# A decoder layer on eight cores: convolution weights in two transfers, ScalarE's detour later, B/C pieces on GpSimd, router steps inside later blocks' values

### What does this kernel compute?

```python
xs, res = split(x @ W_in)
u = silu(causal_conv(xs, conv_k) + conv_b)          # 4 taps, two groups of 128 channels
dbc = u @ W_x;  dt_raw, B, C = split(dbc)           # 64, 16, 16 columns
delta = clip(softplus(dt_raw @ W_dt + b_dt), 0.001, 0.1)
h_t = exp(delta_t * A) * h_{t-1} + delta_t * u_t * B_t
y_t = sum_n(h_t * C_t) + u_t * D
x = layernorm(x + (y * silu(res)) @ W_out)
x = layernorm(x + cross_attention(x, ctx, mask))    # 16 heads of 8
x = layernorm(ffn(x))    # router weights; q, k, v mixed over 8 experts; attention; mixture of 8 experts
```

### Which lines change?

It touches every engine's program. The transfer of the convolution weights is issued in two column halves, the second behind x's second half. TensorE projects the first half's gate before the convolution, convolves group by group, and transposes and projects the second half's input afterwards. VectorE's mask pieces go to GpSimd; ScalarE applies Silu to the first gate at once. The detour goes from unit 2 to unit 4, and the second half's split of B and C goes to GpSimd. The residual is added by TensorE with an identity product into the same bank; the context values are copied by ScalarE and multiplied by GpSimd. In the blocks of the cross-attention, three steps are placed between the two strips of a block's values.

```diff
 # SyncE
-sp.dma_start(conv_k[:], conv_k_in).then_inc(ld["conv"], 16)
+sp.dma_start(conv_k[:, :, 0:P], conv_k_in[:, :, 0:P]).then_inc(ld["conv"], 16)
 sp.dma_start(small[:], a["small"]).then_inc(ld["conv"], 16)
 sp.dma_start(x[:, 1], halves_in(1)).then_inc(ld["x1"], 16)
+sp.dma_start(conv_k[:, :, P:DI], conv_k_in[:, :, P:DI]).then_inc(ld["conv1"], 16)
 # TensorE, start
-warm_up(26)
+warm_up(32)
 x_transposes_in(0)
 ...
 project_in(0, 0, xs_bank(0), "xs_psum0")
-x_transposes_in(1)
+project_in(0, 1, z_bank(0), "z_psum")
 pe.wait_ge(ld["conv"], 32)
-convolve(0)
-project_in(1, 0, xs_bank(1), "xs_psum0")
+convolve(0, [0])
+pe.wait_ge(ld["conv1"], 16)
+convolve(0, [1])
+x_transposes_in(1)
 project_dbc(0)
 gate_columns()
 project_dt(0)
 ...
-project_in(0, 1, z_bank(0), "z_psum")
+project_in(1, 0, xs_bank(1), "xs_psum0")
 spread_b(0)
 spread_c(0)
+spread_b(1)
 # TensorE, units
-if u == 0:
+if u == 2:
     project_dbc(1)
-if u == 1:
+if u == 3:
     project_dt(1)
 # TensorE, project_out(hf): ahead of the wait for g_ready
+for k in range(KH):
+    pe.matmul(ps[:, out_bank(hf), P * k:P * k + P], ident, x[:, hf, k, :], start=(k == 0), stop=False, ...)
 pe.wait_ge(s["g_ready"], hf + 1)
 # TensorE, blocks of the cross-attention and first keys
-x_values(0)
-x1_transposes(1)
+x_values(0, between=lambda: x1_transposes(1))
+x_query(1)
 x_transposes(1)
-x_query(1)
 ...
-x_values(2)
-logits(0)
+x_values(2, between=lambda: logits(0))
 x_back(2)
 x_transposes(3)
-x_values(3)
-x_back(3)
-weights_t(0)
+x_values(3, between=lambda: weights_t(0))
 spread_weights(0)
+x_back(3)
+fill("weigh0", IDLE)
+keys(0)
 spread_weights(1)
-fill("weigh0", IDLE)
-keys_values(0)
+values(0)
 spread_weights(2)
+keys(1)
 n_transposes(1)
-keys(1)
+values(1)
 spread_weights(3)
 logits(1)
-values(1)
 # VectorE
-x_take(1)            # ahead of sim_sq
-link(dve...)         # six mask operations, now mask_pieces() on GpSimd ahead of its first product
+x_take(1)            # ahead of take_dt(0)
 # VectorE, units
-if u == 3:
+if u == 4:
     cap(1)
-if u == 4:
-    take_bc(1)
 # VectorE, mixer_residual(hf)
-link(dve.tensor_tensor(got, x[:, hf].rearrange("p k c -> p (k c)"), got, ALU.add))
 # VectorE, behind the loop
 gated(1)
-context_values()
 ...
+weigh(0)
 x_finish(3)
-weigh(0)
 # ScalarE
+act.preload_act_table_set("silu_and_others")
+gate_branch(0)       # Silu from PSUM, at the start
 ...
-if u == 2:
+if u == 4:
     second_half()    # Silu table, conv_out(1), gate, dbc copied whole to dbc_sb, exp table
+    act.wait_ge(s["scan_done"], 4)
+    carry_out(3)
     dt_exp(1)
 ...
 x_take(3)
+weights_take(0)
 out_take(3)
-weights_take(0)
 # GpSimd
+def second_bc():     # four chained operations of 32 x 256: copy, subtract, copy, subtract
+    ...
 for u in range(UNITS):
     products(u)
     if u == 3:
+        second_bc()
+    if u == 4:
         pool.tensor_tensor(r_dt[:, 1], e_dt[:, 1], r_dt[:, 1], ALU.subtract)...
-    if u == 5:
+    if u == 4:
         pool.tensor_tensor(log_dt[:, 1], log_dt[:, 1], r_dt[:, 1], ALU.add)...
+    if u == PAIRS + 6:
+        context_values()
```

More of the change, by code:

```diff
@@ L168, in decoder_layer @@
         uT = sb("uT", [P, HALVES, HV, TH])
-        dt_raw = sb("dt_raw", [DTR, HALVES, TH])
+        dt_raw = sb("dt_raw", [DTR, TH])
+        dbc_sb = sb("dbc_sb", [96, TH])
+        bc_rest = sb("bc_rest", [64, TH])
+        dt_rows = [dt_raw[:], dbc_sb[0:DTR, :]]
         bc_parts = sb("bc_parts", [96, HALVES, TH], BF16)
@@ L219, in decoder_layer @@
         nrm = sb("nrm", [P, HALVES, KH, C])
+        v_rep = nrm[:].rearrange("p a k c -> p (a k c)")[:, 0:3 * P]
         nT = sb("nT", [P, T])
@@ L284, in z_bank @@
         def z_bank(hf):
-            return (1, 3)[hf]
+            return 3
         def conv_bank(hf, g):
@@ L329, in decoder_layer @@
         N2T, LOGITS2, IDLE = 7, 6, 0
-        ld = {n: sem("ld_" + n) for n in ("x0", "x1", "win", "conv", "small", "wout", "ctx", "masks", "own", "qkv", "o", "moe")}
+        ld = {n: sem("ld_" + n) for n in ("x0", "x1", "win", "conv", "conv1", "small", "wout", "ctx", "masks", "own", "qkv", "o", "moe")}
         s = {n: sem(n) for n in (
-            "xT_psum", "xT_ready", "xs_psum0", "xs_ready", "z_psum", "z_ready", "silu_ready", "conv_psum", "u_ready", "dbc_psum",
-            "dtraw_ready", "bc_ready", "wdt_psum", "e_ready", "ecap_ready", "w_ready", "back_ready", "logsum_ready", "log_ready",
+            "xT_psum", "xT_ready", "xs_psum0", "xs_ready", "z_psum", "z_ready", "conv_psum", "u_ready", "dbc_psum",
+            "dtraw_ready", "bc_ready", "parts_done", "wdt_psum", "e_ready", "ecap_ready", "w_ready", "back_ready", "logsum_ready", "log_ready",
             "delta_psum", "delta_ready", "fills_ready", "warm_ready", "sel_ready", "diag_ready", "nega_ready", "third_ready", "b_psum", "c_psum",
             "dbu_done", "seeded", "first_ready", "carried_ready", "decay_ready", "scan_done", "carry_done", "crep_ready", "prod_done", "sum_done", "g_ready",
-            "wout_psum", "dve_chain", "var_ready", "rstd_ready", "resid_ready", "x1_ready", "x1T_psum", "x1T_ready", "q_psum", "qT_ready",
-            "ctxT_psum", "ctxT_ready", "kv_psum", "kv_ready", "vrep_psum", "kdiag_ready", "vdiag_ready", "vone_ready",
+            "wout_psum", "dve_chain", "pool_chain", "var_ready", "rstd_ready", "resid_ready", "x1_ready", "x1T_psum", "x1T_ready", "q_psum", "qT_ready",
+            "ctxT_psum", "ctxT_ready", "kv_psum", "kv_ready", "vrep_psum", "vrep_ready", "kdiag_ready", "vdiag_ready", "vone_ready",
             "masks_ready", "masksmall_ready", "xs_psum", "xmax_ready", "xsub_done", "xexp_done", "xpT_psum", "xpT_ready",
@@ L360, in _ @@
             sp.dma_start(w_in[:], a["L0_attn_W_in"]).then_inc(ld["win"], 16)
-            sp.dma_start(conv_k[:], a["L0_attn_conv_k"].rearrange("k i o -> i k o")).then_inc(ld["conv"], 16)
+            sp.dma_start(conv_k[:, :, 0:P], a["L0_attn_conv_k"].rearrange("k i o -> i k o")[:, :, 0:P]).then_inc(ld["conv"], 16)
             sp.dma_start(small[:], a["small"]).then_inc(ld["conv"], 16)
             sp.dma_start(x[:, 1], halves_in(1)).then_inc(ld["x1"], 16)
+            sp.dma_start(conv_k[:, :, P:DI], a["L0_attn_conv_k"].rearrange("k i o -> i k o")[:, :, P:DI]).then_inc(ld["conv1"], 16)
             sp.dma_start(w_x[:], a["L0_attn_W_x"].rearrange("(h p) n -> p h n", p=P)).then_inc(ld["small"], 16)
@@ L445, in project_dt @@
                     pe.wait_ge(s["u_ready"], HV * HALVES)
+                else:
+                    pe.wait_ge(s["z_ready"], 1)
                 for h in range(HV):
-                    mm = pe.matmul(ps[:, dt_bank(hf, h), TH * hf * h:TH * hf * h + TH], w_dt[:, P * h:P * h + P], dt_raw[:, hf, :],
+                    mm = pe.matmul(ps[:, dt_bank(hf, h), TH * hf * h:TH * hf * h + TH], w_dt[:, P * h:P * h + P], dt_rows[hf],
                                    start=True, stop=True)
@@ L548, in project_out @@
                 pe.wait_ge(ld["wout"], 16)
-                pe.wait_ge(s["g_ready"], hf + 1)
                 if hf:
-                    pe.wait_ge(s["vdiag_ready"], 1)
+                    pe.wait_ge(s["vrep_ready"], 1)
                 else:
@@ L556, in project_out @@
                 for k in range(KH):
+                    pe.matmul(ps[:, out_bank(hf), P * k:P * k + P], ident, x[:, hf, k, :], start=(k == 0), stop=False,
+                              skip_group_check=True)
+                pe.wait_ge(s["g_ready"], hf + 1)
+                for k in range(KH):
                     for h in range(HV):
                         mm = pe.matmul(ps[:, out_bank(hf), P * k:P * k + P], gT[:, h, P * k:P * k + P], w_out[:, h, :],
-                                       start=(h == 0), stop=(h == HV - 1))
+                                       start=False, stop=(h == HV - 1), skip_group_check=True)
                 mm.then_inc(s["wout_psum"], 1)
@@ L574, in _ @@
             pe.wait_ge(s["sel_ready"], 1)
-            project_in(0, 1, z_bank(0), "z_psum")
+            project_in(1, 0, xs_bank(1), "xs_psum0")
             spread_b(0)
             spread_c(0)
+            spread_b(1)
             pe.wait_ge(s["e_ready"], HV)
             project_in(1, 1, z_bank(1), "z_psum")
-            pe.wait_ge(s["z_ready"], 1)
-            spread_b(1)
             context_t()
@@ L653, in x_transposes, with x_values @@
                 tr.then_inc(s["xpT_psum"], 1)
-            def x_values(i):
+            def x_values(i, between=None):
                 if i:
@@ L688, in x_values @@
                                   xpT[i % 2][0:2 * REST, 8 + pair, :], start=False, stop=True, skip_group_check=True)
+                if between:
+                    between()
                 strips_of(1).then_inc(s["xav_psum"], 1)
@@ L756, in _ @@
             n_transposes(0)
-            x_values(2)
-            logits(0)
+            x_values(2, between=lambda: logits(0))
             x_back(2)
             x_transposes(3)
-            x_values(3)
-            x_back(3)
-            fill("parts0", IDLE)
```

(70 more changed lines are left out.)

### What did one profiled run look like?

One profiled execution on the slowest core, in us unless ns is written; L12 is line 12 of the kernel. 1 busy time (PEld: TensorE's weight loads), 2 busy tenths in 40 slices (PEclk: granted clock), 3 DMA queues, 4 the chain that ended last, 5 costly groups with the idle time before them and its releaser, 6 DMA issues.

```text
span 174.3 us, 2327 instructions; the slowest of 8 cores (170.0 to 174.3 us)
## 1 busy us (share of the span) xinstructions
PE 129.5 (74%) x793; PEld 83.9 (48%) x799; DVE 121.8 (70%) x222; ACT 73.8 (42%) x165; POOL 68.2 (39%) x65
## 2 busy tenths in 40 slices
PE   6449992699755776587767777769679979999960
PEld 6348681335222222254322364447357958876640
DVE  0239799939999998999999990995562666025373
ACT  0005889788851965555511245355302022160310
POOL 1027205996929466653865110062051630000331
PEclk9978999569999789999999999999956999999996
DMA  2998970000000000000000000000000000000000
GB/s 48 266 260 230 246 190 5 0 0 2 2 0 0 0 0 0 0 0 4 2 0 0 0 4 0 0 2 4 0 0 6 0 0 0 4 0 0 0 0 17
DMA packets 9518, 5.62 MB, mean 32 GB/s; under 512 B 840, under 2 KB 9173, under 8 KB 9506
## 3 DMA queue, kind: packets, MB, share of 16 engines
q1 hardware_dynamic: 9506, 5.47, 12.2%
HBM read 5.40 MB, written 0.07 MB: 31 GB/s over the span
## 4 chain that ended last, share of the span: by engine, by line
DVE 35%; PE 30%; issue 12%; ACT 10%; POOL 5%; DMA 4%; SPq 1%; DVEq 1%; POOLq 0%; ACTq 0%
DVE states L1056 13%; DVE ps L1030 7%; DMA x<-in_x 4%; PE ps L787 4%; PE ps L797 3%; PE ps L428 3%; ACT decay L1427 3%; PE ps L677 2%; PE ps L778 2%; PE ps L438 2%; PE ps L649 2%; POOL soft L1638 1%; DVE xs_max L1152 1%; PE ps L891 1%; PE ps L523 1%
## 5 line engine op out<-in xcount | busy, mean ns | idle before, releaser
L523 PE MATMUL ps<-prod,const 128*128 128x512 f32 x60 | 32.2, 663 | 3.2 <-POOL prod L1638 3.1
L1638 POOL TENSOR_TENSOR prod<-states,c_rep 128x1024 f32<-128x1024 f32 x10 | 23.7, 2371 | 17.1 <-DVE states L1056 15.4
L1056 DVE TENSOR_TENSOR_SCAN states<-decay,ps 128x1024 f32<-128x1024 f32 x11 | 25.1, 2286 | 4.0 <-ACT carry L1439 2.8
L1649 POOL TENSOR_TENSOR rstd<-var_eps,minus_half 128x2 f32<-128x2 f32 (+1 forms) x6 | 3.9, 654 | 52.3 <-DVE var_eps L1089 52.3
L1030 DVE TENSOR_TENSOR ps<-du,ps 128x1024 f32<-128x1024 f32 x16 | 19.6, 1227 | 1.0
L1427 ACT ACTIVATE decay<-delta,neg_a 128x255 f32<-128x255 f32 x44 | 18.6, 497 | 0.6 <-DVE delta L990 0.6
L523 PEld LDWEIGHTS ps<-prod,const 128*128 128x128 f32 x60 | 11.3, 204 | 14.3 <-issue 9.5
L497 PE MATMUL ps<-bc_parts,sel 96*128 96x256 bf16 x32 | 6.5, 288 | 13.9 <-DVE ps L1030 13.9
L1638 POOL TENSOR_TENSOR prod<-states,late 128x1024 f32<-128x1024 f32 x5 | 11.7, 2349 | 8.6 <-DVE states L1056 8.5
L497 PEld LDWEIGHTS ps<-bc_parts,sel 96*128 96x128 bf16 x32 | 2.6, 100 | 24.8 <-issue 24.4
L1056 DVE TENSOR_TENSOR_SCAN states<-late,ps 128x1024 f32<-128x1024 f32 x5 | 11.4, 2286 | 0.7 <-DVE ps L1038 0.6
(11 more groups left out here) (243 smaller groups left out, 264.5 us busy)
## 6 DMA issues: line engine op xcount, KB each, us to landing
w<-in_L_ffn_w SPq DMA_DIRECT2D x2, 512.0 KB, 8.6
conv_k<-in_L_attn_conv_k SPq DMA_DIRECT2D x1, 512.0 KB, 5.5
w_k<-in_L_ffn_k_proj SPq DMA_DIRECT2D x1, 512.0 KB, 6.9
w_v<-in_L_ffn_v_proj SPq DMA_DIRECT2D x1, 512.0 KB, 8.2
w_q<-in_L_ffn_q_proj SPq DMA_DIRECT2D x1, 512.0 KB, 9.1
w_o<-in_L_ffn_o_proj SPq DMA_DIRECT2D x1, 512.0 KB, 8.7
const<-in_consts SPq DMA_DIRECT2D x1, 258.0 KB, 5.9
x<-in_x SPq DMA_DIRECT2D x2, 128.0 KB, 5.0
```

Source lines behind the costliest of these rows:

```text
L523: mm = pe.matmul(bank(y_bank(hf)), ident, products_of[u][:, HV * i:HV * (i + 1), :], start=(m == 0 and i == 0), stop=(m == PAIRS - 1 and i ...
L1056: dve.tensor_tensor_scan(states[:, u % 2].rearrange("p q t -> p (q t)"), decay[u % 3].rearrange("p q t -> p (q t)"), d_bu.rearrange("p q t ...
L1638: pool.tensor_tensor(products_of[u].rearrange("p (n h) t -> p n h t", n=2), states[:, u % 2].rearrange("p (n h) t -> p n h t", n=2), c_rep ...
```

### How long did it take before?

| | us |
|---|---|
| median of 3 runs (lowest, highest) | 175.38 (174.84, 175.6) |
| the profiled execution's own time | 176.04 |
| its span on the slowest core (core 2) | 174.3 |
| spans of the eight cores | 170.0 to 174.3 |
| VectorE busy | 121.8 |
| TensorE busy | 129.5 |
| ScalarE busy | 73.8 |
| GpSimd busy | 68.2 |

### What did the forecast say?

The prediction took a start waiting for data, then one dependent chain, and a scan loop filled by VectorE as the bounds; 2 + 3.5 + 1.3 + 1.2 = 8 us off 175.4, some perhaps returning as waits, gave 168.0 us, range 164.5 to 171.8.

### What happened to the run time?

New time over old: 1.0249, so slower.

| | before | after |
|---|---|---|
| median of 6 executions, us | 175.68 | 179.73 |
| lowest to highest | 174.84 to 175.88 | 178.25 to 180.24 |
| the profiled execution's own time | 176.04 | 179.39 |
| spans of the eight cores | 170.0 to 174.3 | 166.2 to 177.3 |

The ratio of after to before is 1.0249, with a 95% interval of 1.0199 to 1.0299 (the medians of the table give 1.023): the kernel became slower, where 168.0 us were forecast.

The account below looks back on a forecast made before the run.

Parts of the forecast that it names:

- its sum: Whole kernel: start 2, loop 3.5, behind the loop 1.3 and 1.2, together 8 us off 175.4.
- The start gains 2 us: Before the scans: 1 to 1.8 us from the earlier convolution start, 0.5 us from the projection leaving the chain.
- The loop gains 3.5 us: Scan loop: VectorE's wait before scan 3 shrinks, its B/C split goes to GpSimd; about 3.5 us gained.
- the wait of 2.81 us for ScalarE's detour: Before scan 3 on VectorE: falls to under 1 us, the later detour lying behind decays already made.
- The four operations take about 2.8 us on GpSimd: After scan 4: the B and C split, four half-wide operations, about 2.8 us on GpSimd, just fitting between products.
- Behind the loop 2.5 us are gained: After the scans: 1.3 us from values, residual and query's projection; net 1.2 us from earlier first keys.
- The way to slower that the forecast named: Loop: GpSimd's four pieces take some 3 us each, not 0.7, losing 9 us, giving 177 us; slower 0.04.

### Why was the prediction wrong?

The prediction was 168.0 us, 7 to 8 us faster; measured were 179.73 us, slower than before by a ratio of 1.0249.

**The main cause is TensorE's granted clock, which the forecast did not have at all.** The step that failed is its sum: it took every product at the speed of the trace before, on all cores, and put a fall of the clock at nothing. In every recorded execution of the changed kernel two to eight cores show a mean granted clock of about 0.80, and the slowest of these sets the time. In the profiled execution they are granted 0.81 of TensorE's full clock from about 11 us to the end of the dense work; the two cores without it took 166.2 and 167.0 us and the six with it 175.1 to 177.3 us; at the end a core at 0.81 was 11.0 us later than one at 0.95. The new start brings it: put alone into the kernel before, it gave 184.55 us against 175.65, with low cores in all six executions. And the changed kernel without it is fast: with 26 warm-up products instead of 32, nothing else altered, it took 170.72 us, a ratio of 0.9706 (0.9619 to 0.9793), with no low core in four executions; with 16 it took 171.18, again with none in four.

Before the fall TensorE was at work almost without a break on most cores: a longer warm-up, then transposes, two projections instead of one, and the convolution 0.02 us behind them, where TensorE before stood still for 1 to 4 us ahead of the second half's transposes and the convolution. Neither half of this alone brought the low clock in most executions. The kernel before with 32 warm-up products took 175.42 us and no core fell in ten executions. The changed kernel with a wait of 2 to 2.8 us ahead of the convolution kept its clock in 9 of 11, and took 175.52 us. The changed start with 26 products kept it in 7 of 9. Longer warm-up and no wait together lowered the clock in 14 of 14. In the two profiled executions with low cores, both cores of each of the five fallen pairs had run the eight projection products in 1.97 to 2.31 us, and each of the three spared pairs had a core that took 2.48 to 3.78. Why a pair can run the same start at full speed and be spared, as cores 0 to 3 did with 26 products (1.99 us each), no run here settles.

The Trainium skill, on its page "TensorE: Matmul & The Clock Gate", in Part 1 (section "Seeing it yourself"), tells of a peak-current limiter that takes a whole die to 13/16 of the clock. The level agrees with this trace, whose low cores are granted 0.81 in a stretch; the extent does not, since here cores fall by neighbouring pairs (0 and 1, 2 and 3, 4 and 5, 6 and 7) and the other pair of the same die can keep its clock, as cores 0 and 1 did at 0.949 and 0.970 beside cores 2 and 3 at 0.811 and 0.806. That a current limit is what acts here, no run shows.

Point by point, with the cores that kept their clock; the means are over the eight cores of one profiled execution each, of the kernel before and of the changed kernel with 26 warm-up products:

- *The start gains 2 us, since half of the weights are enough and the transposes and a projection leave the chain.* The first scan began at 21.8 us against 24.9, 3.1 us earlier. But the named steps do not give this by themselves: with the new transfers and TensorE's new order alone in the kernel before, the first scan stayed at 24.9, with VectorE at its mask operations until 15.7 us on core 0. That these go to GpSimd is part of the change, and the forecast did not count it. So the term was 1 us too small, and the steps that it names do not carry it alone. (The forecast speaks of eight convolution products up to 16.43 us; its row has sixteen.) The same earlier convolution is one of the two conditions of the low clock.
- *The loop gains 3.5 us: the wait of 2.81 us for ScalarE's detour shrinks to under 1 us, and four operations leave VectorE.* The first half of this failed. The wait grew to 3.6 to 6.5 us (mean 4.2), and the loop, from first scan to the gate's multiplication, took 73.45 us against 72.99, so that 0.5 us were lost. The forecast placed the detour behind decays already made and did not follow the step sizes that come out of it. On core 0 of the changed kernel their projection stood on TensorE behind unit 2's sums and two spreads and ran at 41.63, though its input was ready at 39.40, and ScalarE's exponentials and VectorE waited for it, 5.07 us in all. With the projection moved ahead of the sums the wait was 2.3 to 2.9 us on the eight cores (mean 2.7) and the loop 72.25 us. So the queue order is about 1 to 1.5 us of the wait, and the rest is the detour.
- *The four operations take about 2.8 us on GpSimd and fit between products.* On core 0 they took 0.39, 0.66, 0.39 and 0.66 us, 2.3 us from first start to last end. The next product began behind them at 41.94, 3.3 us after its scan had ended, but no wait of VectorE in the rest of the loop is put down to GpSimd. The way to slower that the forecast named, 3 us for each of them (176.4 us by its own figures, not 177), did not happen; the kernel became slower in another way.
- *Behind the loop 2.5 us are gained.* From the gate to the last operation it was 69.5 us against 72.2, 2.7 us gained: 3.3 ahead of the first keys, and 0.6 lost behind them. The term was right in size.

So the sum of the parts on cores that keep their clock is 3.1 - 0.5 + 2.7 = 5.3 us where 8 were forecast: the loop fell short by 4 us, and the start made up for 1. The 170.72 us of the kernel with 26 products lie within the forecast's range of 164.5 to 171.8, but with the loop's term wrong; what took the changed kernel out of the range is the clock.

### What carries over to other kernels?

When a change closes TensorE's waits on all cores at once, look first at the granted clock of every core, not at the slowest core's chain: a kernel with less waiting can be slower because it is granted a lower clock. A warm-up is a size to be tried, since 26 products for 32 made 170.7 us of 179.7. And when a detour of one engine is moved, follow each of its inputs through the order of the engine that makes it: here about 1 to 1.5 of the 4.2 us of wait were TensorE's queue order and not ScalarE's work.

### What did the runs show of the hardware?

- TensorE has a granted level of 0.81 that is neither of its two levels, and cores take it by neighbouring pairs, from about 11 us to the end of the dense work. It cost this kernel about 10 us of span (175.1 to 177.3 against 166.2 and 167.0), little of it (2 us of 74 on core 5) in the loop that VectorE fills.
- It varies between executions of one kernel: of 38 executions of the kernel before, over all comparisons, five took 183 to 184.5 us, with one pair at 0.80; of nine of the changed kernel with 26 warm-up products, in two versions, two did.
- A wait of 2 to 2.8 us of TensorE, put in against the low clock, cost more than its length (175.52 us, against 171.18 with the shorter warm-up of 16 products in its place): on three of eight cores the convolution behind it took 5.2 to 5.4 us instead of 3.7, and on the slowest it was granted 0.67 as a mean of 12 to 16 us.
